# Reordering the first stage and the two query-stack steps of a decoder layer

## The diff under test

Five orders change; every computation stays, and only one operation changes its engine. The store of the high and low queries (`put_rows(1, ...)`) is issued right behind that of the keys. The bias sum of the queries is computed before the second half of the inputs is turned. ScalarE fills three of the four groups of key rows later, around its gelus. In steps 7 and 11 TensorE does the first scores of the next step before stack 2 and the last turned scores before it turns the output. There, stack 3 is copied by VectorE and not by ScalarE, and ScalarE takes the copy of the output before stack 0 and exponential 2 before stack 2.

```diff
--- before.py
+++ after.py
@@ -421,6 +421,9 @@
             sp.wait_ge(khi_ready, 2)
             sp.wait_ge(klo_ready, 2)
             put_rows(0, khl[0], 4, K_PARTS)
+            sp.wait_ge(qhi_ready, 2)
+            sp.wait_ge(qlo_ready, 2)
+            put_rows(1, qhl, 4, Q_PARTS)
             sp.wait_ge(rows_ready, 3)
             for s in range(1, STEPS):
                 n, b = s // B, s % B
@@ -435,10 +438,6 @@
                 for j in range(J):
                     sp.dma_start(kbd[32 * j:32 * j + 32, s % 2, :, j, :].bitcast(F32),
                                  kst[n][32 * j:32 * j + 32, :, b, :].bitcast(F32)).then_inc(kbd_ready[s % 2], 16)
-                if s == 1:
-                    sp.wait_ge(qhi_ready, 2)
-                    sp.wait_ge(qlo_ready, 2)
-                    put_rows(1, qhl, 4, Q_PARTS)
                 move_rows(s)
                 for pair in PAIR_LOADS.get(s, ()):
                     load(pair)
@@ -549,6 +548,7 @@
             pe.wait_ge(natural_copied, 1)
             compose(0)
             turn_inputs(0, 0, bank[0])
+            sum_bias(0, "qp2T", "cqb", "bq")
             compose(1)
             turn_inputs(0, 1, bank[1])
             pe.wait_ge(pads_ready, 2)
@@ -558,7 +558,6 @@
                 pe.wait_ge(compose_copied, c + 1)
                 convolve(0, convq, c, bank[5 + c]).then_inc(q_done, 1)
                 if c == 0:
-                    sum_bias(0, "qp2T", "cqb", "bq")
                     sum_bias(1, "kp2T", "ckb", "bk")
 
             def time_scales():
@@ -800,18 +799,20 @@
                 if inputs is not None:
                     second_inputs(inputs)
                 if making is not None:
+                    scores(s + 1, 0)
                     second_stack(making, 2)
-                    scores(s + 1, 0)
                 if now:
                     scoresT(s, 2)
                 if making is not None:
                     scores(s + 1, 1)
                     second_stack(making, 3)
+                if now:
+                    scoresT(s, 3)
+                if making is not None:
                     turn_out(s - 1)
+                if making is not None:
                     scores(s + 1, 2)
                     scores(s + 1, 3)
-                if now:
-                    scoresT(s, 3)
                 if s == STEPS - 2:
                     turn_inputs(2, 0, bank[7])
                 if 1 <= s < STEPS:
@@ -955,9 +956,7 @@
                 .then_inc(natural_copied, 1)
             copy_fold(1)
             copy_composed(0, convq)
-            fill_keys(1)
             copy_inputs(0, 0, 0)
-            fill_keys(2)
             copy_inputs(0, 1, 1)
 
             def first_tap(n, r, w, bias):
@@ -1004,11 +1003,13 @@
             act.activation(tau2r[:, :, :, :].rearrange("p r h d -> p (r h) d"),
                            pa[:, t0:t0 + 2 * H].unsqueeze(2).broadcast_to([P, 2 * H, DK]), ACT.Copy).then_inc(const_ready, 1)
             first_tap(1, 0, "del1", "del1b")
-            fill_keys(3)
             early_gelu(0)
             first_tap(1, 1, "del1", "del1b")
             early_gelu(1)
+            fill_keys(1)
+            fill_keys(2)
             late_gelu(0)
+            fill_keys(3)
             act.wait_ge(bias_folded, 2)
             act.wait_ge(k_done, 1)
             high_keys(0, 0, 7, foldb[:, 1:2])
@@ -1091,10 +1092,6 @@
                 act.wait_ge(q_stacked, G * (1 + c) + g + 1)
                 act.activation(half(qst[:, g, :, :], c), four(7), ACT.Copy).then_inc(qst_ready, 1)
 
-            def last_stacked(c):
-                act.wait_ge(q_stacked, G * (1 + c) + 4)
-                act.activation(half(qst[:, 3, :, :], c), four(5), ACT.Copy).then_inc(qst_odd, 1)
-
             for s in range(STEPS + 1):
                 inputs, making = {6: 0, 10: 1}.get(s), {7: 0, 11: 1}.get(s)
                 if making is not None:
@@ -1108,23 +1105,21 @@
                     act.wait_ge(logits_done, 1)
                     act.activation(sc[:, 0:HB, :], bank[7][:, 0:HE].rearrange("p (b e) -> p b e", b=HB), ACT.Exp,
                                    scale=-1.0).then_inc(scores_ready, 1)
-                if making is not None:
-                    second_stacked(making, 0)
                 if s >= 1:
                     copy_o(s - 1)
                 if s in (0, 2):
                     delta_weights(s // 2)
+                if making is not None:
+                    second_stacked(making, 0)
                 if s < STEPS:
                     exponential(s, 0)
                     exponential(s, 1)
-                if making is not None:
-                    second_stacked(making, 2)
                 if inputs is not None:
                     copy_inputs(1, inputs, 7)
                 if s < STEPS:
                     exponential(s, 2)
                 if making is not None:
-                    last_stacked(making)
+                    second_stacked(making, 2)
                 if s < STEPS:
                     exponential(s, 3)
                 if s == STEPS - 2:
@@ -1635,6 +1630,7 @@
                     second_stacked(c, 1)
                     maximum(s + 1, 0)
                     maximum(s + 1, 1)
+                    second_stacked(c, 3)
                 if s == STEPS - 1:
                     first_sigmoids()
                 if s == STEPS:
```

## What the kernel has to compute

```python
def attention(x, ...):                      # 16 heads of 8
    q_in = linear(x, Wq, bq); Q = linear(concat(q_in, conv1d(q_in, convq)), qproj)
    k_in = linear(x, Wk, bk); K = linear(concat(k_in, conv1d(k_in, convk)), kproj)
    tau = sigmoid(conv(gelu(depthwise(x, tau1)), tau2))      # scales the queries
    delta = sigmoid(conv(gelu(depthwise(x, del1)), del2))    # shifts the keys' scores
    return linear(softmax(Q @ K.T / sqrt(8) * tau + delta) @ V, Wo)

x = x + attention(layernorm(x), ...)
x = x + cross_attention(layernorm(x), ctx, mask)   # queries from x, keys and values from ctx
x = x + experts(layernorm(x))                      # route to 8 of 64, gate, up, down, plus a shared expert
```

## Where the time went without the edit

| what | value |
|---|---|
| time, median of 3 runs | 302.11 us (301.8 to 302.25) |
| profiled execution, its own time | 301.8 us |
| profiled execution, span | 300.0 us |
| TensorE matmul busy | 286.9 us (96%) |
| VectorE busy | 228.2 us (76%) |
| ScalarE busy | 192.6 us (64%) |
| GpSimd busy | 184.9 us (62%) |

### Profiler output for the unedited kernel

The page is one execution under the profiler, slowest core; times in us unless marked ns, Lnnn a source line. Parts: engine busy times, 40 slices in busy tenths (PEclk is TensorE's granted clock), DMA queues, the critical chain, the costliest instruction groups (busy, mean ns, idle before and its releaser), DMA issues.

```text
span 300.0 us, 5440 instructions
## 1 busy us (share of the span) xinstructions
PE 286.9 (96%) x1721; PEld 204.2 (68%) x1721; DVE 228.2 (76%) x511; ACT 192.6 (64%) x354; POOL 184.9 (62%) x259
## 2 busy tenths in 40 slices
PE   8999989999999999899979999999999999999994
PEld 3665756666665655465655788888888888888883
DVE  3797897799678877988894759889966666666664
ACT  2887857877885666567553788666564655555553
POOL 8430070297509872974187699999965665665661
PEclk9999999999999999999999999999999999999999
DMA  7722364458485341350002536665433343344411
GB/s 254 251 29 45 122 197 112 114 158 235 86 220 101 79 110 64 90 141 2 2 1 43 186 133 202 217 198 176 136 101 127 117 166 131 116 140 134 125 59 35
DMA packets 30636, 37.18 MB, mean 124 GB/s; under 512 B 5136, under 2 KB 19856, under 8 KB 30608
## 3 DMA queue, kind: packets, MB, share of 16 engines
q1 hardware_dynamic: 30608, 36.84, 42.6%
HBM read 28.43 MB, written 3.93 MB: 108 GB/s over the span
## 4 chain that ended last, share of the span: by engine, by line
PE 77%; DVE 11%; POOL 5%; issue 2%; ACT 2%; DMA 1%; ACTq 0%; DVEq 0%; POOLq 0%
PE bank L487 54%; PE bank L865 5%; PE bank L867 5%; PE bank L866 5%; DVE rawmax L1303 2%; POOL stacks L1832 2%; PE bank L691 2%; PE bank L673 1%; PE bank L648 1%; DMA xres<-x 1%; PE bank L493 1%; PE bank L660 1%; PE bank L696 1%; POOL xn L306 1%; POOL stacks L1838 1%
## 5 line engine op out<-in xcount | busy, mean ns | idle before, releaser
L1868 POOL TENSOR_TENSOR qbd<-vs,qbd 128x512 fp32r<-128x512 f32 x65 | 83.5, 1287 | 33.5 <-ACT qbd L1180 33.4
L487 PE MATMUL bank<-khl,stacks 128*128 128x512 f32 x396 | 101.5, 392 | 1.8 <-DVE vs L1663 1.8
L487 PEld LDWEIGHTS bank<-khl,stacks 128*128 128x128 f32 x396 | 73.6, 188 | 18.7 <-issue 3.7
L1694 DVE TENSOR_TENSOR conv<-bank,conv 128x512 f32<-128x512 f32 x60 | 41.5, 691 | 31.4 <-ACT bank L1144 28.1
L1144 ACT ACTIVATE bank<-bank 128x512 f32<-128x512 f32 x61 | 35.5, 582 | 43.9 <-PE bank L487 43.9
L1303 DVE TENSOR_REDUCE rawmax<-bank 128x4 f32<-128x512 f32 x64 | 43.2, 684 | 8.7 <-PE bank L487 7.8
L1180 ACT ACTIVATE qbd<-vs 128x512 fp32r<-128x512 f32 x65 | 40.7, 625 | 7.1 <-DVE vs L1671 4.6
L1702 DVE TENSOR_TENSOR vs<-conv,bank 128x512 f32<-128x512 f32 x61 | 41.9, 687 | 2.1
L487 PE MATMUL bank<-stacks 128*128 128x512 f32 x96 | 41.2, 477 | 1.1 <-DVE stacks L1613 0.6
L1062 ACT ACTIVATE conv<-bank 128x512 f32<-128x512 f32 x64 | 35.2, 596 | 7.6 <-PE bank L487 6.9
L1832 POOL TENSOR_TENSOR stacks<-ring,stacks 128x384 fp32r<-128x384 f32 x33 | 33.6, 1018 | 1.4
(11 more groups left out here) (240 smaller groups left out, 439.0 us busy)
## 6 DMA issues: line engine op xcount, KB each, us to landing
conv<-coefficient_rows SPq DMA_DIRECT2D x122, 128.0 KB, 2.9
ring<-w SPq DMA_DIRECT2D x33, 192.0 KB, 3.5
stacks<-stacks SPq DMA_DIRECT2D x68, 64.0 KB, 2.1
split_rows<-stacks SPq DMA_DIRECT2D x6, 256.0 KB, 2.4
stacks<-split_rows SPq DMA_DIRECT2D x16, 96.0 KB
split_rows<-khl SPq DMA_DIRECT2D x3, 512.0 KB, 4.3
stacks<-split_rows SPq DMA_DIRECT2D x8, 192.0 KB
pa<-pack_a SPq DMA_DIRECT2D x1, 706.0 KB, 5.3
```

The costliest lines, as they stand in the source:

```text
L487: return pe.matmul(out, lhsT, rhs, start=start, stop=stop)
L1694: dve.tensor_tensor(out, gate, spread[:, n % ROWS, :, :], ALU.mult).then_inc(gate_scaled, 1)
L1868: pool.tensor_tensor(hlo[:, n % 4, :].rearrange("p (b t) -> p b t", b=4), hx[n % 4], hhi[:, n % 4, :].bitcast(F32).rearrange("p (b t) -> p ...
```

## Forecast, written ahead of the run

The prediction took TensorE, busy for 96% of the span, as the bound. From 302.1 it added 0.2 (front) and 1.0 (steps 7 and 11), took off 0.3 (GpSimd wait) for 303.0, then a little more: 302.8 us, range 301.2 to 304.0.

## Timing with the edit

Change in run time: +0.68%.

| | before | changed |
|---|---|---|
| time, median (runs) | 301.96 us (4) | 304.14 us (4) |
| range of the runs | 301.77 to 302.25 us | 303.63 to 304.26 us |
| ratio, 95% interval | | 1.0068 (1.005 to 1.0086) |
| profiled execution, its own time and span | 301.8, 300.0 us | 303.79, 302.0 us |
| TensorE matmul busy | 286.9 us | 288.7 us |

The kernel before was run 31 times more beside the experiments: 19 runs took 301.77 to 302.32 us, and 12 took 303.67 to 304.76 us at a granted clock of 0.983 to 0.989. The four runs of the table have none of the long ones; against the mean of the 31, 302.79 us, the changed kernel would be slower by 0.45%. It was not run again itself.

What follows compares the result with a forecast made beforehand.

Steps and rivals of the forecast that it cites:

- the parts to which the forecast gave a cost of 0.9 us: Bias sum's place and orders of steps 7 and 11: 0.2 us in the front, 1.0 us in the steps, 0.3 us back.
- The earlier store of the queries: Front, DMA queue: the store is issued while the queue would wait for the keys; put at nothing.
- they fall into ScalarE's idle stretches: Front: ScalarE's 0.71 us key fills, before between its gelus, now fall into idle stretches.
- The bias sum ahead of the turning of the second half of the inputs: Front: ScalarE's copy and first taps come about 0.8 us later; 0.1 to 0.3 us of it reaches the query stacks.
- Step 7: Last query stack's copy on VectorE delays the maxima split; TensorE's 0.44 us wait there grows by about 0.5 us.
- Step 11: Last query stack's copy on VectorE delays the maxima split; TensorE's 1.09 us wait there grows by about 0.5 us.
- took only 0.2 us off for it: VectorE's small operations stretch and shrink with GpSimd's work beside them; a little off, from 303.0 to 302.8 us.
- The last exponential of step 7: Step 7: it comes about 0.9 us sooner, its scores no longer behind the output's turn and two maxima scores; GpSimd starts on it.
- TensorE's 0.3 us wait for GpSimd: After step 7's last exponential: GpSimd starts sooner, so this wait goes, giving 0.3 us back.
- the old sum: Whole kernel: 302.1 + 0.2 + 1.0 - 0.3 = 303.0, a little off for VectorE's small operations: 302.8 us.

Runs made afterwards that it cites:

- run 31: Not a label but a count: the unchanged kernel before, run 31 times more beside the experiments; mean 302.79 us.

## Looking back

### Why the prediction was wrong

The forecast was 302.8 us with a range of 301.2 to 304.0; the kernel took 304.14 us. That it would be slower was right, but by luck: the size and the reason were wrong, and the parts to which the forecast gave a cost of 0.9 us cost nothing together (with the store and the fills put back the kernel took 301.75 us).

The main cause: the block copies of step 1 (the DMAs that lay out that step's keys for its scores, `kbd`) are issued at 36.87 us instead of 35.06 us. Eight copies of the maxima rows (`get_maxima`), which wait for ScalarE's key fills and so start late, and then six stores of key and query rows (`put_rows`) stand ahead of them in the one DMA queue. TensorE's first scores of step 1 start 1.7 us later, after 1.98 us idle, and its granted clock is at half for some 6.8 us, from within that idle on. Either part alone is harmless: with the store alone put back the kernel took 301.85 us, with the fills alone put back 301.81 us, with both put back 301.75 us. With the copies just as late, but TensorE kept at work by eight unused matmuls and its clock at full, it took 303.21 us; the traces put 1.26 us on the late copies and 0.84 us on the clock.

Point by point:

- "The earlier store of the queries is issued while the queue would wait for the keys; I put it at nothing." This is the step that failed. Taken alone it is true: before, the queue stood idle from 32.34 to 35.06 us, and with the fills in their old places the six stores fit, and delayed the block copies by 0.15 us. But the same change moved the fills, and what was said of them was only that they fall into ScalarE's idle stretches. They do, and nothing that they delay reaches the stacks (ScalarE's copy of them starts at 29.49 against 29.47 us); what was not followed is who waits for the last fill. Before, the maxima copies held the queue from 17.73 to 24.86 us, where nobody needed it; now they hold it from 24.86 to 32.04 us. The keys' store starts 1.13 us late, and the six stores take 4.61 us of issue, where the two groups of three took 1.31 and 1.52 us before; one of the six alone takes 1.89 us. The 2.7 us in which the queue had stood idle were spent twice.
- The half clock was not in the sum at all. Behind the wait of 2.0 us TensorE worked for 5.9 us more at half rate, which cost another 0.84 us. From 42 to 48 us it was busy without a pause, where before it had 0.9 us of idle from 42 to 46 us. The Trainium skill, "TensorE: Matmul & The Clock Gate", section "What's actually happening", says that the throttled clock is the default state and activity releases it; the trace agrees, as the clock fell from 1.00 to 0.50 between 40 and 41 us, with TensorE idle from 39.56 to 41.54 us, and rose again between 47 and 48 us, with TensorE busy without a pause before.
- The bias sum ahead of the turning of the second half of the inputs: 0.1 to 0.3 us were expected. TensorE's order lost nothing, and VectorE's chain of taps, 1.0 us later (its last one started at 24.27 us against 23.30), reached the stacks without a delay: with store and fills put back, the turning of the maxima of step 1 (`turn_max`) stood at 46.18 us against 46.16.
- Step 7: 0.5 us were expected from the last query stack's copy moving to VectorE, 0.47 us were measured between the `turn_max` of steps 7 and 8. The account (VectorE runs without a gap from the second maximum to the split of the maxima, for which TensorE waits) holds there, though the held time sits partly ahead of the scores of step 9 (0.36 us) rather than at the split, whose wait went from 0.44 to 0.33 us.
- Step 11: 0.5 us were expected, and nothing was measured (10.55 us between the two `turn_max` before, 10.54 us after). VectorE does have 0.68 us more, and its first small operation of the split (`negmax<-rawmax`) starts 0.47 us later than in proportion. But it took 0.94 us beside a GpSimd operation before and 0.48 us now, and in both traces it ended 0.04 to 0.05 us after that GpSimd operation did (at 121.45 against 121.41 us before, 123.47 against 123.42 us after). So the later start cost nothing: by these rows GpSimd's operation set the end. The forecast said that VectorE's small operations stretch and shrink with GpSimd, and took only 0.2 us off for it. The lines, two of the kernel before and two of the changed one:

```profile
120.41 1.00 POOL L1832 TENSOR_TENSOR stacks<-ring,stacks 128x384 fp32r<-128x384 f32 x1
120.51 0.94 DVE L1310 CAST negmax<-rawmax 128x16 fp32r<-128x16 f32 x1
...
122.42 1.00 POOL L1828 TENSOR_TENSOR stacks<-ring,stacks 128x384 fp32r<-128x384 f32 x1
122.99 0.48 DVE L1305 CAST negmax<-rawmax 128x16 fp32r<-128x16 f32 x1
```

- The last exponential of step 7 was to come sooner, GpSimd with it, and TensorE's 0.3 us wait for GpSimd was to go: this held. GpSimd started 1.06 us later in a trace that runs 2.11 us late there, so 1.05 us sooner in proportion (0.9 was expected), and the time from the `turn_max` of step 10 to that of step 11 became 0.54 us shorter. Only the 0.3 us wait is accounted for; the other 0.2 us are not traced to one wait.

The last four points sum to about -0.1 us, where the prediction had +0.9. The two errors had opposite signs and hid much of each other: the old sum with the 2.1 us of the queue and the clock added would have given 304.9 us, 0.8 us too much.

### What to carry to other kernels

When a producer moves later, follow its semaphore into the DMA queue: a queue that issues in program order makes every later transfer wait for it, also those that have nothing to do with it. Slack in a queue is one account, so moves that are each free must be summed against it together. And price a new wait of TensorE with the clock that follows it, not by its length alone; what that clock costs depends on the idle time that TensorE has left to make up for it.

### What the runs showed of the hardware

- Issue time depends on what was issued just before. Three stores of 256 KB took 1.31 us to issue when the queue had been idle for 6 us, and 3.04 us right behind eight maxima copies of 64 KB whose issue had just ended. It is one store that is held: in the three kernels that issue stores right behind the maxima copies the longest took 1.89, 1.94 and 1.93 us, in the other three 0.53 to 0.64 us. In the changed kernel it is the second of the six; the other five took 0.43 to 0.56 us each. What holds it is not shown. Data was still moving slowly then: in the changed kernel DMA moved 70 to 82 GB/s from 30 to 33 us, and 334 to 401 GB/s from 35 to 38 us. The Trainium skill, "DMA: Bandwidth & Descriptors", section "Queues, rings and completion order", says that on each of the DMA engines descriptors are consumed in ring order; that would fit stores whose data stand behind that of the maxima copies, but no run here moved the stores to another queue to show it.
- The clock can fall with little idle and at no cost that the times show. With the store alone put back the means of single microseconds (0.51, 0.50, 0.50, 0.78 from 41 us on) put it at half for over three microseconds, and with both put back (0.72, 0.50, 0.50, 0.57 from 39 us on) do the same, with no wait of TensorE over 0.3 us between 36 and 50 us, and the times were 301.85 and 301.75 us. In the kernel before TensorE has about 0.9 us of idle from 42 to 46 us (busy 0.61, 0.86, 0.68 and 0.92 of four single microseconds), which can take up what slower matmuls need. The longer fall of the changed kernel, some 6.8 us around a 2.0 us wait, cost 0.84 us.
- A small operation of VectorE can last until a GpSimd operation beside it ends. The first operation of the maxima's split took 0.17 us in the kernel before where GpSimd ran nothing beside it (at 80.32 us). Ahead of the `turn_max` of step 12 it took 0.94 us there, 0.48 us in the changed kernel and 0.47 us with store and fills put back, and each time ended 0.03 to 0.05 us after the GpSimd operation beside it.
- Left open: the kernel before took about 304 us in 12 of 31 runs at a clock of 0.983 to 0.989. There is no trace of one of these runs. None of the 30 runs of the three kernels with store, fills or both put back did, the highest being 302.12 us; one of the 10 runs with the unused matmuls took 304.25 us, at 0.994. The 30 share the orders of steps 7 and 11 and the bias sum's place; which of these it is, or whether it is that at all, was not tried.
